# Rows of h transposed by DMA instead of TensorE, the last block's row tiles reordered on VectorE, and w1 chunks loaded ahead of w2

## The diff under test

The 128 TensorE transposes of h and the ScalarE copies behind them are gone. VectorE writes the high and low rows of a block into one buffer (`hrow_hi`, `hrow_lo`), and SyncE issues eight DMA transposes for a block, which write `xtTh` and `xtTl` with features on partitions; the up projection reads these. For blocks 0 to 6 they run during attention; those of block 7 are issued behind the 16 weight loads and ahead of the load of b2. The FFN of block 1 waits for block 7's. In the last block VectorE's work on the four tiles is interleaved, three of the four rows of h are made on ScalarE, and the mean factor `mk` is made once for all tiles. For each expert w1 chunks 0 to 2 are loaded, then w2 chunk 0, w1 chunk 3 and the rest of w2. The first up projection waits for the low part of w1 only ahead of the product that needs it. ScalarE and VectorE split w1 chunks 0 to 2 first, and VectorE does the rest of the router's chain behind them. One warm-up of 48 TensorE transposes of the identity stands behind the logits.

The declarations of semaphores and of the small buffers `dene` and `nbias` (in place of `dsq`) and blank lines are left out of the diff.

```diff
@@ -136,6 +137,9 @@
         xtf = accs[:, :, :].rearrange("p t w -> p (t w)")[:, 0:BLK]
         xdiag = xn_f[:, 0]
+        hrow = xn_f[:, 1].rearrange("p t d -> p (t d)").bitcast(F16)
+        hrow_hi = hrow[:, 0:TB * D]
+        hrow_lo = hrow[:, TB * D:2 * TB * D]
         b2all = xn_f[:, :, :, :].rearrange("p u t d -> p (u t) d")
@@ -284,13 +287,9 @@
             at = 4 * IB * (jp - LATE) + 18 * IB if jp < NP - 1 else 0
             return lw16[:, at:at + 2 * IB], lw16[:, at + 2 * IB:at + 4 * IB]
-        def htdst(b, part):
-            if b < NB - 3:
-                return sc16[:, b % 2, part, :]
-            if b == NB - 1:
-                return sc16[:, 1, part, :]
-            return acc16[:, (2, 0)[b - (NB - 3)] + part, :]
+        HT = 16 * 2 * TB
+        AT_RAW = (0, 2, 3, 6)
+        AT_X1 = (1, 4, 5, 7)
         halves = (slice(0, TB // 2), slice(TB // 2, TB))
@@ -320,17 +319,40 @@
             load_lw(1, LWCUT[1], LWCUT[2])
             load_lw(2, 0, LWCUT[0])
+            def h_transposes(b, landed):
+                for buf, rows in ((xtTh, hrow_hi), (xtTl, hrow_lo)):
+                    for t in range(TB):
+                        sp.dma_start_transpose(bass.AP(buf, b * BLK + t * P, [[NB * BLK, P], [IB, KD], [1, P]]),
+                                               rows[:, t * D:(t + 1) * D]).then_inc(landed, 16)
+            for b in range(NB - 1):
+                sp.wait_ge(epi_ok, b + 1)
+                h_transposes(b, ht_in)
             for e in range(TOP):
                 sp.wait_ge(route_ok, e + 1)
                 ex = sp.value_load(eidx[0:1, e:e + 1], min_val=0, max_val=E - 1)
-                for f in range(FP):
-                    q = e * FP + f
-                    sp.dma_start(w1f[:, q], w1_d[bass.ds(ex, 1), :, f * FC:(f + 1) * FC]
-                                 .rearrange("a (k p) f -> p (a k) f", p=P)).then_inc(w1_in[q], 16)
-                    sp.dma_start(w2f[:, q], w2_d[bass.ds(ex, 1), f * FC:(f + 1) * FC, :]
-                                 .rearrange("a (s p) d -> p (a s) d", p=P)).then_inc(w2_in[q], 16)
+                def load_w1(f):
+                    sp.dma_start(w1f[:, e * FP + f], w1_d[bass.ds(ex, 1), :, f * FC:(f + 1) * FC]
+                                 .rearrange("a (k p) f -> p (a k) f", p=P)).then_inc(w1_in[e * FP + f], 16)
+                def load_w2(f):
+                    sp.dma_start(w2f[:, e * FP + f], w2_d[bass.ds(ex, 1), f * FC:(f + 1) * FC, :]
+                                 .rearrange("a (s p) d -> p (a s) d", p=P)).then_inc(w2_in[e * FP + f], 16)
+                for f in range(FP - 1):
+                    load_w1(f)
+                load_w2(0)
+                load_w1(FP - 1)
+                for f in range(1, FP):
+                    load_w2(f)
+            sp.wait_ge(h_high, 1)
+            sp.wait_ge(h_low, 1)
+            h_transposes(NB - 1, ht_last_in)
+            sp.wait_ge(ht_last_in, HT)
             sp.dma_start(b2all, bass.AP(b2_d.tensor, 0, [[0, P], [D, E], [1, D]])).then_inc(b2_in, 16)
@@ -357,6 +379,7 @@
             pool.memset(hsum[:, :], 0.0).then_inc(consts, 1)
             pool.memset(mk[:, :], 0.0).then_inc(x1_kept, 1)
+            pool.memset(nbias[:, :], 0.0).then_inc(ht_in, 1)
             pool.iota(rev[:, :], [[-1, E]], base=E, channel_multiplier=0,
@@ -407,11 +430,20 @@
                 pool.wait_ge(ec, EC * b + 7 + 2 * TB)
                 finish_x1(b)
-            for t in range(TB):
-                for u in range(2):
-                    part_power(3 * NB - 2 + 2 * t + u, u, slice(t, t + 1))
-            pool.wait_ge(mk_ok, TB)
-            pool.wait_ge(h_tile, TB)
+            def tile_power(at, u, t):
+                part_power(3 * NB - 2 + at, u, slice(t, t + 1))
+            tile_power(AT_RAW[0], 0, 0)
+            tile_power(AT_X1[0], 1, 0)
+            tile_power(AT_RAW[1], 0, 1)
+            tile_power(AT_RAW[2], 0, 2)
+            tile_power(AT_X1[1], 1, 1)
+            tile_power(AT_X1[2], 1, 2)
+            tile_power(AT_RAW[3], 0, 3)
+            tile_power(AT_X1[3], 1, 3)
+            pool.wait_ge(mk_ok, 1)
+            pool.wait_ge(h_tile, TB - 1)
+            pool.wait_ge(h_last, 1)
             finish_x1(NB - 1)
@@ -559,20 +591,6 @@
             with pe.Fori(1, NB - 1) as b:
                 attention(b)
-            def h_transposes(b):
-                pe.wait_ge(epi_ok, b + 1)
-                for part, src in enumerate((xtTh, xtTl)):
-                    dst = htdst(b, part)
-                    for k in range(KD):
-                        for t in range(TB):
-                            at = b * BLK + t * D + k * P
-                            mm = pe.transpose(dst[:, k * IB + t * P:k * IB + t * P + P],
-                                              src[:, at:at + P], ident[:, :])
-                mm.then_inc(ht_last if b == NB - 1 else ht_ok, 1)
             lb = NB - 1
@@ -612,17 +630,9 @@
                 for t in range(2, TB):
                     pv_tile(jp, t)
-            for t in range(TB - 1):
+            for t in range(TB):
                 for jp in range(LATE + 1, NP):
                     pv_tile(jp, t, stop=(jp == NP - 1))
-            pe.wait_ge(z_ok, NB * NP)
-            h_transposes(0)
-            h_transposes(1)
-            for jp in range(LATE + 1, NP):
-                pv_tile(jp, TB - 1, stop=(jp == NP - 1))
-            pe.wait_ge(ht_hi, 1)
-            pe.wait_ge(ht_lo, 1)
-            h_transposes(2)
             def mean_part(rows, first=False, last=False):
@@ -639,32 +649,17 @@
                     mean_part(hsum, first=True)
                 mean_part(accs[:, t, 0:D])
-            pe.wait_ge(ht_hi, 2)
-            pe.wait_ge(ht_lo, 2)
-            h_transposes(3)
-            pe.wait_ge(h_tile, TB)
+            pe.transpose(acc[:, 2, 0:E * FT], b1rows[:, :], identf[0:E * FT, 0:E * FT]).then_inc(b1t_ok, 1)
+            pe.wait_ge(h_last, 1)
             mean_part(accs[:, TB - 1, 0:D], last=True).then_inc(hmean_ok, 1)
             pe.wait_ge(meanT_ok, 1)
             for k in range(KD):
                 mm = pe.matmul(acc[:, 1, 0:E], meanT[:, k:k + 1].broadcast_to([P, P]), gate[:, k, :],
                                start=(k == 0), stop=(k == KD - 1))
             mm.then_inc(logit_ok, 1)
-            pe.transpose(acc[:, 2, 0:E * FT], b1rows[:, :], identf[0:E * FT, 0:E * FT]).then_inc(b1t_ok, 1)
-            pe.wait_ge(ht_hi, 3)
-            pe.wait_ge(ht_lo, 3)
-            h_transposes(4)
-            pe.wait_ge(b1c_ok, 1)
-            h_transposes(5)
-            pe.wait_ge(lexp_ok, 1)
-            pe.wait_ge(route_ok, TOP)
-            h_transposes(6)
-            pe.wait_ge(ht_hi, 4)
-            pe.wait_ge(ht_lo, 4)
-            warm_up(WARM // 8 * 2, 1)
-            h_transposes(NB - 1)
-            pe.wait_ge(ht_hi, 5)
-            pe.wait_ge(ht_lo, 5)
-            warm_up(WARM // 8 * 2, 0)
+            pe.wait_ge(z_ok, NB * NP)
+            warm_up(WARM // 8 * 6, 1)
+            pe.wait_ge(ht_in, HT * (NB - 1) + 1)
             def up(b, q, u, n, loaded=False, first=False):
@@ -672,9 +667,10 @@
                 if not loaded:
                     pe.wait_ge(w1_hi, q + 1)
-                    pe.wait_ge(w1_lo, q + 1)
                 for s in range(2):
-                    for i, (wm, hm) in enumerate(((w1h, xnTh), (w1l, xnTh), (w1h, xnTl))):
+                    for i, (wm, hm) in enumerate(((w1h, xtTh), (w1h, xtTl), (w1l, xtTh))):
+                        if not loaded and s == 0 and i == 2:
+                            pe.wait_ge(w1_lo, q + 1)
                         for k in range(KD):
@@ -683,8 +679,9 @@
                 pe.wait_ge(g_ok, n + 1)
                 if fresh and q == 0:
-                    pe.wait_ge(ht_hi, NB - 1)
-                    pe.wait_ge(ht_lo, NB - 1)
+                    pe.wait_ge(b1c_ok, 1)
+                    pe.wait_ge(lexp_ok, 1)
+                    pe.wait_ge(route_ok, TOP)
                 if not loaded:
@@ -737,10 +734,9 @@
                     down(b, q, q % 2, n, loaded=not first, fresh=first)
             up(0, 0, 0, 0, first=True)
-            pe.wait_ge(ht_last_hi, 1)
-            pe.wait_ge(ht_last_lo, 1)
             up(0, 1, 1, 1, first=True)
             ffn(0, first=True)
+            pe.wait_ge(ht_last_in, HT)
             with pe.Fori(1, NB - 1) as b:
@@ -854,19 +850,18 @@
                 attention(b)
             attention(NB - 1, last=True)
-            def copy_hT(b):
-                act.wait_ge(ht_ok, b + 1)
-                act.activation(xnTh[:, b * BLK:(b + 1) * BLK], htdst(b, 0), ACT.Copy).then_inc(ht_hi, 1)
-                act.activation(xnTl[:, b * BLK:(b + 1) * BLK], htdst(b, 1), ACT.Copy).then_inc(ht_lo, 1)
-            for b in range(3):
-                copy_hT(b)
-            act.wait_ge(h_tile, TB)
-            act.activation(bass.AP(xtTh, (NB - 1) * BLK, [[NB * BLK, P], [D, TB], [1, D]]), accs[:, :, 0:D],
-                           ACT.Copy).then_inc(h_high, 1)
```

(152 more changed lines are left out.)

## The program it belongs to

```python
def attn(x, W, b):                       # x: [1, 4096, 256]
    x_tran = x @ W + b
    w = einsum('bsd,btd->bst', x_tran, x) * lw        # lw[s, t] = 1 / (|s - t| + 1e-7), 0 for s == t
    w = exp(tanh(w)) * (1 - eye)
    return (w / (sum(w, -1) + 1e-7)) @ x
def ffn(h):                              # E = 8 experts, F = 1024
    p = softmax(mean(h, axis=1) @ gate_w)
    top_w, top_i = top_k(p, 2); top_w /= sum(top_w)
    return sum of top_w[e] * (gelu(h @ w1[e] + b1[e]) @ w2[e] + b2[e]) over the two experts
x = x + LN(attn(LN(x)))
x = x + LN(ffn(LN(x)))                   # h is LN(x)
```

## Where the time went without the edit

| | before |
|---|---|
| median of 3 runs | 1073.34 us (1073.31 to 1073.45) |
| the profiled execution | 1073.34 us |
| its span in the profile | 1071.5 us |
| TensorE busy | 1056.7 us (99%) |
| VectorE busy | 746.2 us (70%) |
| ScalarE busy | 428.2 us (40%) |
| GpSimd busy | 87.1 us (8%) |
| the 16 weight loads, 256 KB each, to landing | 5.5 us median |
| the load of b2, 1024 KB, to landing | 9.8 us |

### One profiled run, no edit

The page is one execution under the profiler, slowest core; times in us unless marked ns, Lnnn a source line. Parts: engine busy times, 40 slices in busy tenths (PEclk is TensorE's granted clock), DMA queues, the critical chain, the costliest instruction groups (busy, mean ns, idle before and its releaser), DMA issues.

```text
span 1071.5 us, 19991 instructions
## 1 busy us (share of the span) xinstructions
PE 1056.7 (99%) x7393; PEld 711.2 (66%) x7393; DVE 746.2 (70%) x1151; ACT 428.2 (40%) x521; POOL 87.1 (8%) x81
## 2 busy tenths in 40 slices
PE   8999999999999999999999999999999999999998
PEld 5666666666666666666666666676666666666665
DVE  8998687588578579669669668768654554544546
ACT  5655443433343443443443344448333222222221
POOL 2223001001001001002002001020000000000001
PEclk9999999999999999999999999999999999999999
DMA  9000000000000000000000000006000000000001
GB/s 322 3 0 0 1 1 0 0 0 0 0 0 0 0 0 0 0 0 0 0 0 0 0 1 1 0 2 197 1 1 20 20 0 20 20 0 20 20 0 41
DMA packets 14506, 18.44 MB, mean 17 GB/s; under 512 B 1360, under 2 KB 13968, under 8 KB 14096
## 3 DMA queue, kind: packets, MB, share of 16 engines
q1 hardware_dynamic: 13584, 17.80, 4.8%
q10 hardware_dynamic: 896, 0.30, 0.1%
HBM read 13.87 MB, written 4.23 MB: 17 GB/s over the span
## 4 chain that ended last, share of the span: by engine, by line
PE 90%; DVE 6%; issue 3%; ACT 1%; POOL 0%; DVEq 0%; ACTq 0%; POOLq 0%
PE sc L460 28%; PE sc L679 15%; PE acc L472 9%; PE acc L474 9%; PE acc L476 9%; PE acc L696 5%; PE acc L699 5%; PE acc L698 5%; PE sc L449 2%; DVE htot L1071 1%; DVE zbuf L999 1%; PE sc L501 1%; DVE ph L1016 1%; DVE pl L1018 1%; PE sc L435 1%
## 5 line engine op out<-in xcount | busy, mean ns | idle before, releaser
L780 ACT ACTIVATE zbuf<-zbuf 128x1024 f32<-128x1024 f32 x128 | 135.3, 1057 | 337.3 <-DVE zbuf L999 337.2
L472 PE MATMUL acc<-vmat,ph 128*128 (+1 forms) x976 | 265.9, 272 | 2.3 <-DVE pl L1018 2.3
L474 PE MATMUL acc<-vmat,ph 128*128 (+1 forms) x976 | 266.9, 273 | 0.0
L476 PE MATMUL acc<-vmat,pl 128*128 (+1 forms) x976 | 265.2, 272 | 0.0
L999 DVE TENSOR_TENSOR zbuf<-sc,lw 128x1024 f32<-128x1024 f32 x128 | 156.6, 1223 | 147.8 <-PE sc L460 146.3
L1018 DVE TENSOR_TENSOR pl<-ebuf,ph 128x1024 f16<-128x1024 f32 x124 | 170.1, 1372 | 4.3
L885 ACT ACTIVATE ebuf<-sc,b1sel 128x512 f32<-128x512 f32 x128 | 81.1, 684 | 209.9 <-PE sc L679 209.9
L460 PE MATMUL sc<-xtTh,xnTh 128*128 (+1 forms) x508 | 151.0, 379 | 1.1 <-ACT xnTh L819 1.1
L460 PE MATMUL sc<-xtTh,xnTl 128*128 (+1 forms) x508 | 151.1, 379 | 0.0
L460 PE MATMUL sc<-xtTl,xnTh 128*128 (+1 forms) x508 | 151.1, 379 | 0.0
L1337 DVE CAST ph<-ebuf 128x1024 f16<-128x1024 f32 x62 | 43.0, 694 | 142.4 <-PE acc L699 142.3
(11 more groups left out here) (215 smaller groups left out, 1083.9 us busy)
## 6 DMA issues: line engine op xcount, KB each, us to landing
lw<-in_L_ffn_w_dram SPq DMA_DIRECT2D x16, 256.0 KB, 5.5
xres<-in_L_attn_x_dram SPq DMA_DIRECT2D x7, 512.0 KB, 7.0
out_dram<-xres SPq DMA_DIRECT2D x7, 512.0 KB, 2.9
lw<-lflat SPq DMA_DIRECT2D x1, 1792.0 KB, 14.3
lw<-lflat SPq DMA_DIRECT2D x1, 1232.0 KB, 10.0
xn_f<-in_L_ffn_b_dram SPq DMA_DIRECT2D x1, 1024.0 KB, 9.8
lw<-lflat SPq DMA_DIRECT2D x1, 1008.0 KB, 4.9
out_dram<-xres SPq DMA_DIRECT2D x4, 128.0 KB, 1.7
```

What stands on the lines that cost most here:

```text
L472: pe.matmul(acc[:, t, 0:D + 1], ph[:, u, s * IB + t * P:s * IB + (t + 1) * P], vtile(jt, 0, D + 1), start=(start and s == 0), stop=False)
L474: pe.matmul(acc[:, t, 0:D], ph[:, u, s * IB + t * P:s * IB + (t + 1) * P], vtile(jt, VLO, D), start=False, stop=False)
L476: mm = pe.matmul(acc[:, t, 0:D + 1], pl[:, u, s * IB + t * P:s * IB + (t + 1) * P], vtile(jt, 0, D + 1), start=False, stop=(stop and s == 1))
L780: act.activation(zbuf[:, u], zbuf[:, u], ACT.Tanh).then_inc(tanh_ok, 1)
```

## Measured

New time over old: 0.9964, so close to no change.

The changed kernel takes 1069.49 us (1068.97 to 1070.30) against 1073.41 us before (1073.31 to 1073.53), a ratio of 0.9964 with a 95% interval of 0.9955 to 0.9974. It is 3.9 us faster. The forecast was 1072.3 us, with a range from 1070.3.

A forecast was written before the change was run, and what follows sets the result against it. TensorE was taken to bound the kernel, 99% of the span, except in the handover to the FFN. Gains of 1.6 and 0.8 us, against about 2 us for the clock, were put at about 1 us net: 1072.3 us, range 1070.3 to 1076.5.

The forecast's parts named there:

- Where the kernel is bound: Whole kernel: TensorE bounds it, 99% of the span, except in the handover from attention to FFN; elsewhere no cost expected.
- The row tiles: Last block's four tiles on VectorE: 1.2 us off, GpSimd waits filled, perhaps 1 us given back; estimated gain 1.6 us.
- From the last row to the first conversion: Handover, last row of h to w1 conversion: the links stay, so the conversion starts at about 729.5, before at 731.05.
- No wait for the low part, warm-up or transposes, 0.8 us: Between first w1 conversion and first FFN matmul: TensorE no longer waits 0.88 us, gaining another 0.8 us; start near 730.2.
- The clock, minus 2 us: First up projection: after about 4 us of nothing the clock is low; a few us at half speed lose about 2 us.
- The b2 load behind the last transposes: Last block's eight DMA transposes ahead of b2: over 1.5 us each stalls VectorE, then TensorE; time about 1078 us.
- The sum: Handover: 2.4 us earlier start against about 2 us lost to the clock; likeliest net gain about 1 us off 1073.34.

## Afterwards

### Why the prediction was wrong

**The cause of the 3.9 us.** The handover from attention to the FFN got 4.0 us shorter, measured at the first down projection (740.34 to 736.37). The parts of the change were put back in separate runs. The last block's row tiles bring about 1.5 us: with VectorE's old order of them put back, and with all four rows of h on VectorE, the kernel took 1071.02 us for 1069.49 us. Taking the transposes off TensorE and their copies off ScalarE brings about as much. Before, four ScalarE copies of transposed h (727.44 to 731.05) stood in front of the conversion of the first weights; with four such copies put into the changed kernel it took 1072.60 us, part of it for the clock. This part is had only while the clock stays up. With the DMA transposes and little else of the change the kernel took 1073.53 us, no faster than before, since TensorE waited 3.1 us and then ran at half clock (1.00 ahead of the wait, 0.50 behind it); with that wait filled by 32 more warm-up transposes it took 1071.78 us, 1.5 us less than the kernel before. The 0.9 us that are left of the 3.9 are a difference and no measured run, since the parts overlap; they fall to the new order of the weight loads, conversions and splits. That order matters: with only the loads in the old order the changed kernel took 1072.79 us, as the first down projection came 1.9 us later and the clock fell.

**Where the kernel is bound: right.** The forecast put the whole effect into the handover and none into attention. The first statistics of the last block moved by 0.05 us.

**The row tiles: right.** The forecast was 1.6 us from three rows taken off VectorE and from waits for GpSimd filled with other tiles' work. The last row of h ended at 719.42 for 721.24, 1.8 us; with VectorE's old order put back it ended at 721.00, so 1.6 us of it are the new order and the rows on ScalarE.

**From the last row to the first conversion: this step failed.** The forecast said that "the links from the last row to the conversion stay", 9.8 us, and so put the conversion at 729.5. It came at 726.52, 7.1 us behind the row. Up to the issue of the load the links did stay (4.2 us in both). The end was read as the load's landing, but the row of that conversion names no wait, and ScalarE's rows ahead of it are back to back: it was busy, not waiting. The weights had landed at 729.1 and lay for 1.9 us behind copies that the change removes along with the transposes; the forecast priced only TensorE's side. The other 0.8 us are that the load itself landed 2.9 us after its issue and not 3.7. It landed after 2.7 to 3.1 us in all seven kernels that transpose h by DMA, with the old load order, with four copies on ScalarE and with nearly all else as before too. So it goes with that part of the change; by what path, no run shows. Together the term was missed by 2.7 us.

**No wait for the low part, warm-up or transposes, 0.8 us: right in place, wrong in worth.** TensorE started 0.15 us after the conversion's end, for 0.88 us before. But with three up projections done at 735.22, it waited 1.14 us for VectorE, which still had the router's chain, the split of the first activations and the low part of w2 to do. These are VectorE's rows of the changed kernel ahead of the first down projection (end of the chain, low part of the activations, low part of w2):

```profile
733.01 0.23 DVE L1312 SCALAR_TENSOR_TENSOR comb<-rt,rc 128x8 f32<-128x8 f32 x1
...
734.40 1.22 DVE L1330 TENSOR_TENSOR pl<-ebuf,ph 128x1024 f16<-128x1024 f32 x1
...
735.54 0.68 DVE L1321 TENSOR_TENSOR vmat<-lw,vmat 128x512 f16<-128x512 f32 x1
```

With the wait for the low part of w1 put back, the kernel took 1069.71 us: the slack took it up.

**The clock, minus 2 us: it did not happen, for the reason of the failed step.** The forecast saw 4 us of nothing between warm-up and first weights. The warm-up ended at 725.87 and the first up projection began at 727.30, 1.4 us later, with the granted clock at 1.00. Had the conversion stayed late, the clock would have fallen: with four ScalarE copies ahead of it in the changed kernel TensorE waited 3.3 us and the granted clock was 0.50. The price itself was fair: with little but the DMA transposes changed the wait was 3.1 us, the clock fell to 0.50, and filling the wait gave 1.75 us. The Trainium skill ("TensorE: Matmul & The Clock Gate", "HAM oscillation — how this bites in real kernels") has waits for DMA that are long enough make TensorE throttle again, so that the next work starts cold. The traces agree, though the waits here ended on ScalarE or VectorE: after waits of 2.25, 3.1 and 3.3 us the work that followed ran at 0.50, after those of 1.0 to 1.4 us it did not.

**The b2 load behind the last transposes: close, and without effect.** The forecast's strongest way to a slower kernel was a transpose of over 1.5 us. They were issued 1.3 us apart, and b2 behind them; rows of SyncE in the changed kernel:

```profile
734.29 5.15 SPq L326 DMA_TRANSPOSE xtTh<-xn_f  x4
...
739.49 5.11 SPq L326 DMA_TRANSPOSE xtTl<-xn_f  x4
...
747.28 0.36 SPq L356 DMA_DIRECT2D xn_f<-in_L_ffn_b_dram  x1
```

VectorE waited 3.40 us for b2 (until 752.00, where it used b2 at 751.56 before), but TensorE was busy in every microsecond from 745 to 760, so the wait cost nothing.

**The sum.** 1.8 us from the row tiles, 2.7 us between the last row and the conversion and 0.7 us in front of TensorE make the 5.3 us by which the first up projection came earlier; 1.3 us were given back until the first down projection (1.1 us of it the wait for VectorE), and none to the clock. The forecast had 1.6, 0, 0.8 and minus 2. These add up to a gain of 0.4 us and not to the "about 1 us" that it took, and it had no term for what the wait for VectorE gave back.

### What to carry to other kernels

Before a chain is carried over link by link, ask of its longest link whether the consumer was waiting or was busy: a row with no idle time before it was held by its own engine's queue, and what the change takes out of that queue moves it. When a change makes TensorE's data come earlier or removes filler work, check the length of the idle time left in front of the next matmuls: the same change was worth nothing with 3.1 us of it and 1.5 us with 1.0 us. A gain at the start of a pipeline is worth only what the next join lets through.

### What the runs showed of the hardware

A DMA transpose of 128x256 fp16 (64 KB) held SyncE's queue for 1.25 us (64 of them in the changed kernel, 1.17 to 1.29), so that eight in a row move 52 GB/s (64 KB in 1.25 us), while a plain load of 256 KB held it for 0.37 us; the transposes landed 2.4 us after issue in the median, and up to 6.4 us behind the weight loads. The Trainium skill ("Advanced Engine Details and Errata", "X-Bar Transpose (TRN2)") says "TRN2 transpose DMAs are as fast as regular DMAs" and expects 350 to 400 GB/s. For transposes of this size, issued one by one, the traces do not agree: their issue sets the rate.

With the old load order, TensorE had waited 0.74 us between the first and second up projections (until 730.70) and then 2.25 us ahead of the first down projection. The granted clock was 1.00 until 738, 0.62 on average from 738 to 739 and 0.50 from 739 to 741, while the work resumed at 738.30: most of the price fell on matmuls that already ran again. The levels seen are 1.00 and 0.50 (2.4 and 1.2 GHz).
